# A graph network on one core: list of equal edges built earlier and summed on TensorE, zeros spread out, rows prepared beside products

### What does this kernel compute?

```python
h = relu(layernorm(x))                       # x: 3125 nodes x 256
x = x + L0(h)
h = relu(layernorm(x))
x = x + L1(h)
# 53125 edges (src, dst, weight, 64 attributes), ordered by dst: 50000 both ways, 3125 self loops
# L0: h = h @ W_in + b_in; three times:
    pooled = segment_sum(w[:, None] * h[dst], src) + h
    h = relu(bn(relu(bn(pooled @ W1[l] + b1[l])) @ W2[l] + b2[l]))
# L1: e = relu(ea @ ee_w1 + ee_b1) @ ee_w2 + ee_b2
    agg = segment_sum(x[src] + e, dst)       # own loops added, with ea = 0
    h = relu(ln((1 + eps) * x + agg) @ w1 + b1)), and a second 1024-wide layer, then @ w3
    out = relu(ln(x + y))
```

### What was edited?

The three copies of the edge targets for the checks of order are gone; rows of the search are 104 x 512 instead of 107 x 500, loaded by nine transfers (sources on ScalarE's queue), ahead of the zeros. The search starts at once, and the checks run between its steps. The two running sums of the search are taken by TensorE as products with the identity into PSUM. The statistics of x and the input layer come behind the tables. A scatter takes 128 edges (416 instead of 425). The zeros of a row block are issued every third group of edges instead of every group. In front of the products with C_d only nine blocks are turned; the rest is prepared between the products.

```diff
-RP = 125
-SC = E // RP
+RP = 128
+SC = -(-E // RP)
+AHEAD = 7
+CLEAR_AT = 60
...
+        def load_edges(eng, src, dest):
+            wide = bass.AP(tensor=src.tensor, offset=src.offset + RE - SEG, ap=[[RE, NR - 2], [1, HW]])
+            eng.dma_start(dest[1:NR - 1, :], wide).then_inc(S["pair_in"], 16)
...
 # SyncE
+            sp.wait_ge(S["q_clear"], 1)
+            load_edges(sp, t["dst"], dH)
+            sp.wait_ge(S["q_clear"], 3)
+            load_edges(sp, t["edge_weight"], wH)
...
 # VectorE
+            between = {6: check_order, 10: windows, 13: take_flag}
...
+            def compare(i):
+                if i >= 3:
+                    dve.wait_ge(S["dd"], steps["ew", i - 3])
+                    dve.wait_ge(S["pd"], 2 * i - 5)
+                d = near[i]
+                dve.tensor_tensor(eqD[:, i % 3, :], key[:, 0:HW - SEG], key[:, d:d + HW - SEG], ALU.is_equal
+                                  ).then_inc(S["dd"], 1)
...
+            for i, d in enumerate(near):
+                if i in between:
+                    between[i]()
+                if i < last:
+                    compare(i + 1)
+                dve.wait_ge(S["dd"], steps["eq", i])
+                if i >= 2:
+                    dve.wait_ge(S["pd"], 2 * i - 2)
+                dve.tensor_tensor(ewD[:, i % 2, :], eqD[:, i % 3, SEG:HW - SEG].bitcast(F32), wH[:, SEG + d:HW - SEG + d],
+                                  ALU.mult).then_inc(S["dd"], 1)
...
-                dve.tensor_tensor(dupD[:, :], dupD[:, :], eqD[:, i % 3, SEG - d:HW - SEG - d], ALU.add
-                                  ).then_inc(S["dd"], 1)
...
 # ScalarE
+            load_edges(act, t["src"], sH)
...
             act.wait_ge(S["s_init"], 1)
+            act.wait_ge(S["pair_in"], 16 * 9)
+            act.wait_ge(S["x_in"], 32)
             for b in range(FG):
                 clear_rows(b)
...
-                    if isinstance(ps_, int) and g + FG < NB:
-                        clear_rows(g + FG)
+                    if isinstance(ps_, int) and g % 3 == 0 and g // 3 + FG < NB:
+                        clear_rows(g // 3 + FG)
+                    if isinstance(ps_, int) and g >= CLEAR_AT and g % 2 == 0:
+                        clear_counts((g - CLEAR_AT) // 2)
...
 # TensorE
+            def add_equal(i0, i1):
+                for i in range(i0, i1):
+                    pe.wait_ge(S["dd"], steps["eq", i])
+                    pe.matmul(bank[0][0:NR, 0:RE], identR[:, :],
+                              eqD[:, i % 3, SEG - near[i]:HW - SEG - near[i]], start=i == 0, stop=i == last
+                              ).then_inc(S["pd"], 1)
+                    pe.wait_ge(S["dd"], steps["ew", i])
+                    pe.matmul(bank[1][0:NR, 0:RE], ident[0:NR, 0:NR], ewD[:, i % 2, :], start=i == 0, stop=i == last
+                              ).then_inc(S["pd"], 1)
...
+            pe.wait_ge(S["dup_done"], 1)
+            turn_tables(4, tbl, totD, "turnA")
...
             for b in range(NB + 1):
                 if b < NB:
                     turn_input(b)
                 if b:
                     map_input(b - 1)
             pe.wait_ge(S["win_done"], NB)
-            pe.wait_ge(S["dup_done"], 1)
-            turn_tables(4, tbl, totD, "turnA")
...
+            for b in range(AHEAD + 2):
+                turn_block(L, b)
+            turn_rows(0)
+            pe.wait_ge(S["b_cen"], 2)
+            for n_, g, k in stream(L):
+                if g == 0 and k + AHEAD + 2 < NB:
+                    turn_block(L, k + AHEAD + 2)
+                add_counts(n_, g, k)
+                if g == 0 and k + 1 < NB:
+                    turn_rows(k + 1)
```

More of the change, by code:

```diff
@@ L49 @@
 CLS = 8
-SPLIT = SEG
 DUMMY = NP * 3128
-assert RP * SC == E and (NR - 1) * RE + RP == E and DUMMY + E < 1 << 24
+PAD_DST = NP - 1
+PAD_SRC = NP
+assert 4 * NR == SC and DUMMY + RP * SC < 1 << 24
 KC = E // 25
@@ L80 @@
 NG2 = NGR // 2
-assert NGR == FULLG + 1 and NGR % 8 == 0
+assert NGR == FULLG + 1 and NGR % 8 == 0 and GE == RE
 WIN = NP - P
@@ L115, in own @@
             return put(name, shape, region(w), dt)
-        A_d = nc.dram_tensor("A_d", [NP * LDA + E, 1], F32, kind="Internal").ap()
-        C_d = nc.dram_tensor("C_d", [NP * LDA + E, 1], F32, kind="Internal").ap()
-        key_d = nc.dram_tensor("key_d", [E], F32, kind="Internal").ap()
+        A_d = nc.dram_tensor("A_d", [NP * LDA + RP * SC, 1], F32, kind="Internal").ap()
+        C_d = nc.dram_tensor("C_d", [NP * LDA + RP * SC, 1], F32, kind="Internal").ap()
+        key_d = nc.dram_tensor("key_d", [RP * SC], F32, kind="Internal").ap()
         x_nm = own("x_nm", [P, NB, D])
@@ L123, in build @@
         S_T = put("S_T", [P, DH, NP], st_at)
[L126 to L133, removed]
+        eqD = put("eqD", [NR, 3, HW - SEG], st_at, F32R)
+        ewD = put("ewD", [NR, 2, RE], st_at + 6656)
+        totD = put("totD", [NR, RE], st_at + 10752)
         part = put("part", [RP, 2, SC], st_at)
@@ L142, in build @@
         key = put("key", [NR, HW], pt_at + 12544)
[L143 to L147, removed]
+        keyC = put("keyC", [NR, RE], pt_at + 14912)
+        later = put("later", [NR, RE], pt_at + 16960)
+        spare = put("spare", [NR, RE], pt_at + 19008)
+        tbl = put("tbl", [NR, RE], pt_at + 21056)
+        eqC = put("eqC", [NR, 2, RE], pt_at + 23104)
         w2 = put("w2", [P, KH, HID], pt_at)
@@ L166, in build @@
         tblC = put("tblC", [NR, RE], ht_at)
-        cnts = put("cnts", [NR, RE], ht_at + 2016)
+        cnts = put("cnts", [NR, RE], ht_at + 2048)
         KB = put("KB", [RP, KC], ht_at)
@@ L233, in build @@
         ident = own("ident", [P, P])
+        identR = put("identR", [NR, NR], hg_at, F32R)
         pairs = put("pairs", [NGR, NGR], hg_at + 4096)
@@ L311, in build @@
         CH_PER = [(NGR // 4 + (s == (NGR - 1) % 4)) * 16 for s in range(4)]
+        def load_edges(eng, src, dest):
+            wide = bass.AP(tensor=src.tensor, offset=src.offset + RE - SEG, ap=[[RE, NR - 2], [1, HW]])
+            eng.dma_start(dest[1:NR - 1, :], wide).then_inc(S["pair_in"], 16)
+            eng.dma_start(dest[0:1, SEG:HW], src[0:HW - SEG].rearrange("(a e) -> a e", a=1)
+                          ).then_inc(S["pair_in"], 16)
+            eng.dma_start(dest[NR - 1:NR, 0:SEG + RESTE], src[(NR - 1) * RE - SEG:E].rearrange("(a e) -> a e", a=1)
+                          ).then_inc(S["pair_in"], 16)
+        near = range(1, SEG)
+        last = len(near) - 1
+        steps = {}
+        for i in range(last + 1):
+            steps["eq", i] = max(2 * i, 1)
+            steps["ew", i] = 2 * i + 3 if i < last else 2 * i + 2
         @block.sync
         def _(sp):
[L316 to L321, removed]
+            sp.wait_ge(S["q_clear"], 1)
+            load_edges(sp, t["dst"], dH)
+            sp.wait_ge(S["q_clear"], 3)
+            load_edges(sp, t["edge_weight"], wH)
+            sp.wait_ge(S["q_clear"], 4)
             sp.dma_start(x_nm[:, 0:NB - 1, :], t["x"][0:(NB - 1) * P, :].rearrange("(b p) f -> p b f", p=P)
@@ L324, in _ @@
             sp.dma_start(x_nm[0:LASTR, NB - 1, :], t["x"][(NB - 1) * P:N, :]).then_inc(S["x_in"], 16)
[L325 to L333, removed]
+            sp.dma_start(W_in[:, :, :], dram_T(t["L0_gnn_W_in"], DH)).then_inc(S["win_in"], 16)
+            sp.dma_start(b_in[:, :], t["L0_gnn_b_in"].rearrange("(a n) -> a n", a=1)).then_inc(S["win_in"], 16)
             for h in range(2):
@@ L549, in _ @@
[L549 to L555, removed]
-            for h in range(2):
-                c(dve.tensor_tensor(ee1b[32:33, h * D:h * D + D], b1_row[:, :], ee1b[0:1, h * D:h * D + D].bitcast(F32),
-                                    ALU.subtract))
@@ new lines, in check_order @@
+            def check_order():
+                here = dH[:, SEG:SEG + RE]
+                c(dve.tensor_tensor(later[:, :], here, dH[:, SEG + 1:SEG + 1 + RE], ALU.is_gt))
+                c(dve.tensor_reduce(bad[0:NR, 0:1], later[:, :], AX.X, ALU.add))
+                c(dve.tensor_tensor(later[:, :], here, dH[:, 2 * SEG:2 * SEG + RE], ALU.is_equal))
+                c(dve.tensor_reduce(bad[0:NR, 1:2], later[:, :], AX.X, ALU.add))
+                c(dve.tensor_copy(dstF[:, :], here))
+                c(dve.tensor_scalar(dstF[:, :], dstF[:, :], float(N), None, ALU.min))
+                dve.sem_inc(S["q_ready"], 1)
@@ new lines, in windows @@
+            def windows():
+                dve.wait_ge(S["first_done"], 1)
+                c(dve.tensor_scalar(first[:, :], bank[3][0:NGR, 0:1], float(WIN), None, ALU.min))
+                c(dve.tensor_scalar(relQ[:, :], dstF[:, :], first[:, 0:1], None, ALU.subtract))
+                dve.wait_ge(S["b1_in"], 16)
+                c(dve.tensor_copy(ee1b[0:1, 0:D], b1_row[:, :]))
+                c(dve.tensor_copy(ee1b[0:1, D:2 * D], b1_row[:, :]))
+                for h in range(2):
+                    c(dve.tensor_tensor(ee1b[32:33, h * D:h * D + D], b1_row[:, :], ee1b[0:1, h * D:h * D + D].bitcast(F32),
```

(185 more changed lines are left out.)

149 lines of the change are left out of this document (35 added, 114 removed).

### Where does the old version spend its time?

One profiled execution on the slowest core, in us unless ns is written; L12 is line 12 of the kernel. 1 busy time (PEld: TensorE's weight loads), 2 busy tenths in 40 slices (PEclk: granted clock), 3 DMA queues, 4 the chain that ended last, 5 costly groups with the idle time before them and its releaser, 6 DMA issues.

```text
span 2428.2 us, 20128 instructions
## 1 busy us (share of the span) xinstructions
PE 2094.2 (86%) x6940; PEld 1198.6 (49%) x6940; DVE 839.2 (35%) x1599; ACT 579.0 (24%) x1078; POOL 1041.4 (43%) x865
## 2 busy tenths in 40 slices
PE   0495777888995999899998999995998989999995
PEld 0253454555442555344554445543787435456664
DVE  2695454566820002200003000027232134345554
ACT  0133232344200001400005000045101244334442
POOL 0005787888887737777777777200000000000000
PEclk9999998999997999999999999996899999999998
DMA  5205999422352544255551555402693000000000
GB/s 195 61 1 175 337 351 353 119 41 38 95 143 81 149 149 117 50 147 147 155 155 15 144 149 156 151 0 106 203 341 122 0 1 1 9 7 7 7 12 14
DMA packets 110201, 273.36 MB, mean 113 GB/s; under 512 B 47053, under 2 KB 74462, under 8 KB 104723
## 3 DMA queue, kind: packets, MB, share of 16 engines
q1 hardware_dynamic: 68786, 190.54, 24.2%
q10 hardware_dynamic: 14112, 80.08, 8.7%
q0 software_dynamic: 27200, 1.41, 3.4%
HBM read 187.32 MB, written 83.70 MB: 112 GB/s over the span
## 4 chain that ended last, share of the span: by engine, by line
PE 61%; POOL 18%; DVE 9%; issue 6%; SPq 3%; ACT 2%; DMA 1%; DVEq 0%; POOLq 0%
PE bank L1455 29%; POOL A_d L471 18%; PE bank L1540 14%; PE bank L1424 5%; PE bank L1507 5%; PE bank L1528 3%; PE bank L1561 3%; DVE eqD L606 1%; SPq L320 1%; DVE totD L611 1%; DVE ewD L624 1%; DVE dupD L618 1%; PE bank L1406 1%; SPq L332 1%; ACT PT L1135 1%
## 5 line engine op out<-in xcount | busy, mean ns | idle before, releaser
L1455 PE MATMUL bank<-ring,h_nm 128*128 128x512 f32 (+2 forms) x2100 | 805.1, 542 | 32.6 <-DMA ring<-A_d 29.7
L471 POOL DMA_INDIRECT A_d<-wS,idxA x425 | 533.4, 1255 | 325.7 <-DVE wS L648 196.5
L1455 PEld LDWEIGHTS bank<-ring,h_nm 128*128 128x128 f32 x2100 | 396.7, 191 | 406.6 <-issue 200.7
L471 POOL DMA_INDIRECT C_d<-cnt,idxC x425 | 504.4, 1187 | 166.5 <-issue 129.3
L1540 PE MATMUL bank<-za,w 128*128 128x512 f32 (+2 forms) x896 | 341.2, 543 | 12.2 <-ACT za L1221 12.2
L1540 PEld LDWEIGHTS bank<-za,w 128*128 128x128 f32 x896 | 171.2, 192 | 180.3 <-issue 133.5
L1352 PE MATMUL bank<-emb,hot 128*128 128x512 f32 x416 | 126.9, 428 | 30.9 <-issue 24.4
L796 DVE BATCH_NORM_STATS2 bst<-HT 128x6 f32<-128x512 f32 (+2 forms) x42 | 26.3, 626 | 329.0 <-ACT HT L1123 329.0
L1081 ACT ACTIVATE emb<-bank 128x512 fp32r<-128x512 f32 x208 | 113.1, 597 | 112.2 <-PE bank L1338 112.1
L666 DVE SCALAR_TENSOR_TENSOR emb<-bank,emb 128x512 fp32r<-128x512 f32 x208 | 133.3, 682 | 17.2 <-ACT emb L1081 17.2
L1160 ACT COPY PT<-bank 128x512 f32<-128x512 f32 (+2 forms) x28 | 14.9, 532 | 512.3 <-PE bank L1455 512.3
(11 more groups left out here) (203 smaller groups left out, 1971.1 us busy)
## 6 DMA issues: line engine op xcount, KB each, us to landing
ring<-A_d SPq DMA_DIRECT2D x75, 795.0 KB, 4.4
ring<-A_d SPq DMA_DIRECT2D x75, 768.0 KB, 4.3
C_d<-zt ACTq DMA_DIRECT2D x25, 1564.0 KB, 34.4
ring<-C_d SPq DMA_DIRECT2D x25, 795.0 KB, 4.4
ring<-C_d SPq DMA_DIRECT2D x25, 768.0 KB, 4.3
chunk<-in_edge_attr SPq DMA_DIRECT2D x103, 128.0 KB, 3.0
A_d<-wS,idxA POOLq DMA_INDIRECT x425, 3.7
C_d<-cnt,idxC POOLq DMA_INDIRECT x425, 2.8
```

The lines of the kernel that those rows point to most:

```text
L471: pool.indirect_dma_start(dram[:, :], bass.IndirectOffsetOnAxis(ap=idx[:, j:j + 1], axis=0), values[:, j:j + 1], None).then_inc(S[f"{name} ...
L1455: ins = pe.matmul(bank[q][:, 0:w], h_nm[:, k, m * P:m * P + P], ring[:, n_ % NSLOT, at:at + w], start=opens, stop=closes)
```

### How long did it take before?

| | us |
|---|---|
| profiled execution | 2429.92 |
| its span | 2428.2 |
| TensorE busy | 2094.2 |
| VectorE busy | 839.2 |
| GpSimd busy | 1041.4 |
| chain that ended last, TensorE | 61% |
| chain that ended last, GpSimd (scatters of A_d) | 18% |
| chain that ended last, VectorE | 9% |
| TensorE waits for attribute chunks | 31.6 |

### What was predicted before the run?

The prediction took the scatters of A_d, up to the one block 19 needs, to bound the first stage, TensorE after it. 2431.5 - 58 (that stage) - 20 (rows before the products with C_d) = 2353 us, range 2310 to 2388.

### Did it help?

The changed kernel took 2254.1 us against 2430.7 us (medians of four executions each). The predicted 2353 us, range 2310 to 2388, was far too high.

What follows compares the result with a forecast made beforehand.

Steps and rivals of the forecast that it cites:

- scatter 355: Scatter of A_d, in the stage up to block 19: ends near 715 instead of 773 us, so 55 to 60 us stay.
- the halt of the scatters for zeros: Scatters of A_d stop at the 69th for some 40 us, as the zeros of blocks 5 to 9 wait for group 12.
- The case that the prediction put beside its sum: Start to the end of the scatters: if TensorE runs search and input layer at full pace, the gain is near 100 us.
- The search: Before the tables: starts at about 15 us, 2.1 us a step, 85 us in all, first scatter near 112 us.
- The input layer: Now between tables and edge groups: 48.2 + 30.4 us and its turns, some 87 us, with 14 us for statistics.
- Edge groups start no earlier than before: Behind the tables: input layer and statistics, now in front of the edge groups, use up the 90 us earlier first scatter.
- The scatters: Scatters of A_d, up to block 19: the chain before, about 1.57 us each for 364, still setting the stage's end.
- The gain on the edge groups: Edge groups: gain perhaps 20 to 30 us because the zeros no longer fill the queues.
- The rows: Before the products with C_d: nine blocks, about 15 instead of 59 us; 1 us back in each of 25 steps; 20 off.

### Why was the prediction wrong?

**The main cause of the outcome.** The first 790 us, up to the second half of the columns of the first 20 blocks, became 147 us shorter, and the preparation of the rows for the products with C_d 35 us. The main cause is that the tables stood 115 us earlier (first scatter at 86.6 instead of 201.3 us) and that TensorE's work behind them is no longer held up: the edge groups start 56 us earlier, they take 56 us less, and TensorE no longer waits for rows that GpSimd is still scattering, which cost it 29.7 us before (us in total, times, longest):

```profile
PE bank L1455 <- DMA ring<-A_d: 29.7, 2, 18.5
```

In the trace of the changed kernel and in that with the filled wait below, no such wait is left. The table follows TensorE's chain by the starts of its stages, in us. The trace at the high clock is of the changed kernel with one addition: products whose results nothing reads fill a wait of 14 us in front of the input layer (2250 us, 3 us under the changed kernel's 2253).

| | before | after, high clock, wait filled | earlier by |
|---|---|---|---|
| first edge group | 205.8 | 150.3 | 56 |
| end of the edge groups | 628.4 | 516.8 | 112 |
| second half of the first 20 blocks | 789.7 | 642.7 | 147 |
| first product of the wide layers | 1860.0 | 1678.7 | 181 |

The changed kernel itself, 3 us longer, gained 178 us.

Undone one at a time, the parts cost 42 us (the two running sums of the search back on VectorE, 2294 us), 37 us (all rows prepared ahead of the products with C_d again, 2290 us), 34 us (125 edges a scatter, 2287 us) and 26 us (zeros at the old rate, 2279 us), against 2253 us. Such prices need not add up, since each edit changes what the others meet. The earlier list was not taken out by itself; the traces show its search beginning at 12 instead of 97 us. What it gave is paid back in part: from the first scatter to the first edge group there were 4.5 us before, and 64.5 us now, because statistics and input layer stand there.

**What the miss is made of.** The forecast was 99 us too high. It held that scatter 355, the last that block 19 needs, would land near 715 us and set the end of the stage. With 125 edges a scatter, the old price that it had carried over, that scatter landed at 666 us: about 26 us of the difference because the first scatter came at 85.5 and not at 112 us, about 24 us because the halt of the scatters for zeros lasted 16 and not 40 us. The cheaper scatter of 128 edges gave 34 us more, and the rows 17 us more than forecast (37 against 20). The case that the prediction put beside its sum, TensorE at full pace in the search and the input layer (near 100 us in this stage, 2311 us in all), covers the start and the halt; it stays 57 us above the result, most of it scatters and rows.

**The search: mis-sized.** The prediction gave each step 2.1 us, at the pace of the old input layer's products, and the first scatter 112 us. The step took 1.2 us from 48 to 78 us, at a granted clock of 0.99, with TensorE and VectorE both full; the search took 67 us, the first scatter came at 86.6 us. At a granted clock of 0.50, from 40 to 48 us, a step did take 2.13 us: what failed is that a stage at the low clock was taken for the whole search. (Nor does the sum come out as written: 48.2 us for 100 records of 256 columns make 2.9 us of three passes of 512 columns, not 2.1.) The trace of before hides the clock. The same stretch of the two input layers, before and then after:

```profile
120.00:184.00 64.00, 64.00 (x148) 36.65 (x146) 64.00 (x107) 19.82 (x53) 0.00 (x0) 1.00 0.00 1
120.00:184.00 64.00, 64.00 (x148) 36.82 (x148) 0.00 (x0) 20.06 (x53) 40.87 (x43) 0.50 0.02 1
```

Both need 64 us for 148 records, and the column shows 1.00 in one and 0.50 in the other. In the trace of before it stands at 1.00 from the start up to 240 us. The records' length said it: 637 ns for 256 columns there, 387 ns for the same columns in the last wide layer. With the sums of the search back on VectorE the column again read 1.00 while those products took 637 ns.

**The input layer: mis-sized, by the same mistake.** It was put at 87 us. It took 86 us at 0.50 in the traced execution of the changed kernel, and 48 us in traces at the high clock (0.98 with the zeros at the old rate, 1.00 with the wait filled). "Edge groups start no earlier than before" thus fell: they start 56 us earlier, and 15 us earlier even at the low clock (191.0 us). What decides between the two is open. With the wait open TensorE stood at 0.50 before the layer began, in the trace with the zeros at the old rate (2279 us) as in one of the changed kernel (2290 us); the clock then rose within 4 us in the first and not at all in the second. With the wait filled the clock rose among the filling products, and all four executions took 2249 to 2251 us. But all four with 125 edges a scatter, wait open, had the short time too, so four of four is not proof. The Trainium skill, "TensorE: Matmul & The Clock Gate", Part 1 on the clock gate, says that "the default state is throttled, and activity releases the throttle". The filled wait agrees with it (0.50 up to 87 us, 1.00 from 88 us on); the 86 us of unbroken work at 0.50 in other executions do not follow from that sentence, and the traces do not say what decides.

**The scatters: a price carried over.** Each was put at 1.57 us from start to start, as before, so that scatter 355 would still set the end. A scatter of 128 edges takes 0.958 us of GpSimd, one of 125 took 1.187 us before. With 125 of the 128 edges in each, everything else unchanged, it took 1.190 us again, TensorE waited 25.9 us for rows, and the kernel took 2287 us. The change's smallest-looking edit was worth 34 us: without it 144 of the 178 us arrive, with it the scatters leave the chain and the rest arrives too. The Trainium skill, "DMA: Bandwidth & Descriptors", in the section on why a DMA increments its semaphore by 16, says that a transfer goes to the largest number of engines, up to 16, that divides the slowest dimension of both its sides, and that some direct copies issued from GpSimd are an exception. An estimate by that rule of the page, if it holds for an indirect scatter, is 16 engines for 128 rows and 5 for 125. It points the way the runs went; no run here shows how many engines a scatter used.

**The zeros: right mechanism, wrong effect.** The predicted halt of the scatters behind the 69th came: GpSimd waited 30.2 us for zeros with the input layer at the high clock, 71.7 us at the low one, against 40 predicted. It cost nothing, because the scatters were no longer on the chain. The gain on the edge groups, put at 20 to 30 us, was 56 us (422.6 to 366.5 us); spreading the zeros, of A_d and of C_d, gave 26 us of the kernel's time, shown by taking that back (396.5 us for the groups). The other 26 us or so of the groups' gain were not separated.

**The rows: right mechanism, mis-sized.** 20 us were forecast as 44 saved less 25 paid back. 45 us were saved (59 to 14 us) and 9 paid back (74 to 83 us); with the old order the kernel took 37 us more. The turns and VectorE's work fit into the steps at 0.4 us each, not 1 us.

### What carries over to other kernels?

A pace read from a stage is a pace at that stage's clock: compare the length of one record, at equal columns, with another stage's before carrying it to new work, and suspect the clock column where it reads 1.00 without ever changing. When two chains run side by side, price what the change does to both; an edit to the slower one (here 125 to 128 edges a scatter) decides how much of the gains on the other one arrives. Work that TensorE takes up after a wait may begin at the low clock and stay there (here at a price of 38 us, in some executions and not in others); where that work is on the path, filling the wait with products is worth a try.

### What did the runs show of the hardware that was not expected?

An indirect scatter of 128 elements took GpSimd 0.958 us, one of 125 took 1.190 us, with the same indices but for the three left out. The queue behind the scatters of A_d and C_d (packets, MB, share of 16 engines), with 128 and then with 125:

```profile
q0 software_dynamic: 26624, 0.48, 0.8%
q0 software_dynamic: 26624, 1.38, 3.4%
```

It moved nearly three times the bytes with the smaller scatters, in as many packets. And the same 25 blocks of products, after the same 14 us of waiting, ran at a granted clock of 0.50 for 86 us without a pause in some executions and at 0.98 in 48 us in others; with the wait filled the one trace shows 1.00, and all four executions took the short time.
